# A routing table in one product, comparisons on three engines, and the expert steps paired from the second on

### What is the reference?

```python
t = rmsnorm(x, norm_scale)
g = einsum('bth,eh->bte', t, gate_w) + gate_b
top_vals, top_idx = top_k(g, 4)
route_w = softmax(top_vals)
comb = einsum('nke,nk->ne', one_hot(top_idx, 16), route_w)
h = einsum('nh,ech->nec', t_flat, mlp1_w) + mlp1_b      # 192 -> 768, glu and linear halves
a = swiglu(h)                                           # -> 384
y = einsum('nec,ehc->neh', a, mlp2_w) + mlp2_b          # 384 -> 192
return x + einsum('neh,ne->nh', y, comb)
```

### Which lines change?

The table is built once: the low one-hot carries the token's number plus one (`lo_val`), the high one-hot is plain, and `ps_rows` is 45 columns wide and no longer 90; an empty slot is a zero. ScalarE's eight multiplications of the high one-hot are gone. The 32 low comparisons are dealt out as 19 to VectorE, 5 to GpSimd (before: 22 and 10) and 8 to ScalarE, which does each as a Square and a Relu. Of the four `bias2`, the first moves from ahead of the products to between the 16th and the 17th, together with the second. VectorE does all four `add_bias2` ahead of the first `copy_xT`. TensorE's step 0 stands alone; then come 22 pairs (1,2) to (43,44), where before there were 22 pairs (0,1) to (42,43) and a single step 44.

```diff
-            for c in range(POOL_EVERY - 1, PAIRS, POOL_EVERY):
-                g.tensor_scalar(lo_hot[:, c, :], iota_s[:, :], pos_lo[:, c:c + 1], None,
-                                ALU.is_equal).then_inc(s_hot_pool, 1)
+            for c in range(BY_POOL, K * POOL_TILES, K):
+                g.tensor_scalar(lo_val[:, c, :], iota_s[:, :], pos_lo[:, c:c + 1], token_no[:, c // K:c // K + 1],
+                                ALU.is_equal, ALU.mult).then_inc(s_hot_pool, 1)
...
-            act.wait_ge(s_hi, 1)
+            def squared(i):
+                c = K * i + BY_ACT
+                if i >= 2:
+                    act.wait_ge(s_hot_act, i - 1)
+                a.activation(square[:, i % 2, :], iota_s[:, :], ACT.Square, bias=pos_lo[:, c:c + 1],
+                             scale=-1.0).then_inc(s_square, 1)
+
+            def number_where_zero(i):
+                act.wait_ge(s_square, i + 1)
+                a.activation(lo_val[:, K * i + BY_ACT, :], square[:, i % 2, :], ACT.Relu, bias=token_no[:, i:i + 1],
+                             scale=minus_no[:, i:i + 1]).then_inc(s_hot_act, 1)
+
+            act.wait_ge(s_pos, 1)
+            squared(0)
             for i in range(TILES):
-                c = slice(K * i, K * i + K)
-                a.activation(hi_val[:, c, 0, :], hi_val[:, c, 1, :], ACT.Copy,
-                             scale=token_id[:, i:i + 1]).then_inc(s_hi_val, 1)
+                if i + 1 < TILES:
+                    squared(i + 1)
+                number_where_zero(i)
+                if i in (2, TILES - 1):
+                    n = int(i > 2)
+                    act.wait_ge(s_cT, n + 1)
+                    a.activation(combT[:, 4 * n:4 * n + 4, :], ps_cT[n], ACT.Copy, scale=ALPHA).then_inc(s_cTc, 1)
...
-            d.tensor_copy(get_row[:, :], ps_rows[:, 0:MT]).then_inc(s_table, 1)
-
-            link(d.tensor_scalar(pad_now[:, :], ps_rows[:, MT:2 * MT], -SKIP, SKIP, ALU.mult, ALU.add))
-            d.tensor_tensor(put_row[:, :], pad_now[:, :], ps_rows[:, 0:MT], ALU.add).then_inc(s_table, 1)
+            d.tensor_scalar(get_row[:, :], ps_rows, -1.0, 0.0, ALU.add, ALU.max).then_inc(s_table, 1)
+
+            link(d.tensor_scalar(pad_now[:, :], ps_rows, 0.5, SKIP, ALU.is_lt, ALU.mult))
+            d.scalar_tensor_tensor(out=put_row[:, :], in0=ps_rows, scalar=-1.0, in1=pad_now[:, :],
+                                   op0=ALU.add, op1=ALU.add).then_inc(s_table, 1)
...
+            for q in range(4):
+                add_bias2(q)
             for j in range(XTS):
                 copy_xT(j)
-                add_bias2(j)
...
-            bias2(0)
-
...
             for c in range(PAIRS):
+                if c == PAIRS // 2:
+                    bias2(0)
+                    bias2(1)
...
-                ins = t.matmul(ps_rows, lo_hot[:, c, :], hi_val[:, c, :, :],
+                ins = t.matmul(ps_rows, lo_val[:, c, :], hi_hot[:, c, :],
                                start=(c == 0), stop=(c == PAIRS - 1))
...
-            for q in range(1, 4):
-                bias2(q)
+            bias2(2)
+            bias2(3)
...
-            for j in range(0, MT, 2):
-                pair = range(j, min(j + 2, MT))
-                for m in pair:
+            up_128(0)
+            turn_x(2)
+            up_64(0)
+            numbers(0, 2)
+            for j in range(1, MT, 2):
+                for m in (j, j + 1):
                     up_128(m)
                     if m + 2 < MT:
                         turn_x(m + 2)
-                    if m >= 3:
+                    if m == 2:
+                        down(0)
+                    elif m >= 4:
                         down(m - 3)
-                for m in pair:
+                for m in (j, j + 1):
                     up_64(m)
...
-            down(MT - 3)
-            down(MT - 2)
-            down(MT - 1)
+            for j in range(MT - 3, MT):
+                down(j)
```

More of the change, by code:

```diff
@@ L63 @@
 REST = 4
-POOL_EVERY = 3
+BY_POOL, BY_ACT, POOL_TILES = 1, 3, 5
 def audio_tower_kernel(nc, x, tok_w, tok_b, qkv_w, qk_b, v_b, norm_scale, gate_w, gate_b,
@@ L102, in audio_tower_kernel @@
         iota_s = sb("iota_s", [TT, SLOTS], F16)
-        token_id = sb("token_id", [TT, TILES])
+        token_no = sb("token_no", [TT, TILES])
+        minus_no = sb("minus_no", [TT, TILES])
+        square = sb("square", [TT, 2, SLOTS])
         lower = sb("lower", [E, TILES, E], F16)
@@ L184, in audio_tower_kernel @@
         lo = x_sb[:, o:o + nl // 2]
-        lo_hot = x_sb[0:TT, o:o + nl // 2].bitcast(F16).rearrange("p (c s) -> p c s", c=PAIRS)
+        lo_val = x_sb[0:TT, o:o + nl // 2].bitcast(F16).rearrange("p (c s) -> p c s", c=PAIRS)
         glu = [lo[:, c * I:(c + 1) * I] for c in (0, 1)]
@@ L191, in audio_tower_kernel @@
         hi = tokw[:, o:o + nr]
-        hi_val = tokw[0:TT, o:o + nr].bitcast(F16).rearrange("p (c v m) -> p c v m", c=PAIRS, v=2)
+        hi_hot = tokw[0:TT, o:o + nr // 2].bitcast(F16).rearrange("p (c m) -> p c m", c=PAIRS)
         act_a = [hi[:, c * I:(c + 1) * I] for c in (0, 1)]
@@ L217, in audio_tower_kernel @@
         ps_cnt = bank[5][0:E, 0:TT]
-        ps_rows = bank[6][0:SLOTS, 0:2 * MT]
+        ps_rows = bank[6][0:SLOTS, 0:MT]
         ps_cT = [bank[n][0:E, 0:4 * TT].rearrange("p (c t) -> p c t", c=4) for n in (0, 1)]
@@ L303, in audio_tower_kernel @@
         s_hi = sem("s_hi")
-        s_hi_val = sem("s_hi_val")
+        s_hot_act = sem("s_hot_act")
+        s_square = sem("s_square")
         s_hot = sem("s_hot")
@@ L435, in _ @@
             g.iota(int_sb[:, 0, :], pattern=[[1, 160]], base=0, channel_multiplier=0).then_inc(s_iotas, 1)
-            g.iota(int_sb[:, 1, 0:TILES], pattern=[[TT, TILES]], base=0, channel_multiplier=1).then_inc(s_iotas, 1)
+            g.iota(int_sb[:, 1, 0:TILES], pattern=[[TT, TILES]], base=1, channel_multiplier=1).then_inc(s_iotas, 1)
             def root(i):
@@ L597, in _ @@
             a.activation(ev[:, :, :], dv[:, :, :], ACT.Exp).then_inc(s_ev, 1)
-            for n in range(2):
-                act.wait_ge(s_cT, n + 1)
-                a.activation(combT[:, 4 * n:4 * n + 4, :], ps_cT[n], ACT.Copy, scale=ALPHA).then_inc(s_cTc, 1)
-            act.wait_ge(s_hi, 1)
-            for i in range(TILES):
-                c = slice(K * i, K * i + K)
-                a.activation(hi_val[:, c, 0, :], hi_val[:, c, 1, :], ACT.Copy,
-                             scale=token_id[:, i:i + 1]).then_inc(s_hi_val, 1)
+            def squared(i):
[10 more added lines that the diff above has]
+            squared(0)
+            for i in range(TILES):
+                if i + 1 < TILES:
[5 more added lines that the diff above has]
+                    a.activation(combT[:, 4 * n:4 * n + 4, :], ps_cT[n], ACT.Copy, scale=ALPHA).then_inc(s_cTc, 1)
             a.activation(fold_1[:, :], fold_1[:, :], ACT.Silu)
@@ L664, in _ @@
             d.tensor_copy(iota_s[:, :], int_sb[0:TT, 0, 0:SLOTS])
-            d.tensor_copy(token_id[:, :], int_sb[0:TT, 1, 0:TILES])
+            d.tensor_copy(token_no[:, :], int_sb[0:TT, 1, 0:TILES])
+            d.tensor_scalar(minus_no[:, :], int_sb[0:TT, 1, 0:TILES], -1.0, None, ALU.mult)
             d.tensor_copy(iota_c[:, :], int_sb[0:E, 0, 0:MT])
@@ L834, in _ @@
             link(d.tensor_copy(pos_hi, pos_i[:, 2, :]))
-            d.tensor_tensor(hi_val[:, :, 1, :], pos_hi.unsqueeze(2).to_broadcast([TT, PAIRS, MT]),
+            d.tensor_tensor(hi_hot[:, :, :], pos_hi.unsqueeze(2).to_broadcast([TT, PAIRS, MT]),
                             iota_s[:, 0:MT].unsqueeze(1).to_broadcast([TT, PAIRS, MT]),
@@ L842, in _ @@
             d.tensor_scalar(ended[:, :], iota_c[:, :], cnt_c[:, 0:1], None, ALU.is_ge).then_inc(s_ended, 1)
-            for c in [c for c in range(PAIRS) if c % POOL_EVERY < POOL_EVERY - 1]:
-                d.tensor_scalar(lo_hot[:, c, :], iota_s[:, :], pos_lo[:, c:c + 1], None,
-                                ALU.is_equal).then_inc(s_hot, 1)
+            for i in range(TILES):
+                for c in (K * i, K * i + 2) if i < POOL_TILES else (K * i, K * i + 1, K * i + 2):
+                    d.tensor_scalar(lo_val[:, c, :], iota_s[:, :], pos_lo[:, c:c + 1], token_no[:, i:i + 1],
+                                    ALU.is_equal, ALU.mult).then_inc(s_hot, 1)
             dve.wait_ge(s_own, 1)
@@ L1091, in _ @@
             for c in range(PAIRS):
+                if c == PAIRS // 2:
+                    bias2(0)
+                    bias2(1)
                 if c % K == 0:
[L1094 to L1097, removed]
-                ins = t.matmul(ps_rows, lo_hot[:, c, :], hi_val[:, c, :, :],
+                    if c == 0:
+                        pe.wait_ge(s_hi, 1)
+                    i = c // K
+                    pe.wait_ge(s_hot, 2 * (i + 1) + max(i + 1 - POOL_TILES, 0))
+                    pe.wait_ge(s_hot_act, i + 1)
+                    pe.wait_ge(s_hot_pool, min(i + 1, POOL_TILES))
+                ins = t.matmul(ps_rows, lo_val[:, c, :], hi_hot[:, c, :],
```

(24 more changed lines are left out.)

### What did one profiled run look like?

The page is one execution under the profiler, slowest core; times in us unless marked ns, Lnnn a source line. Parts: engine busy times, 40 slices in busy tenths (PEclk is TensorE's granted clock), DMA queues, the critical chain, the costliest instruction groups (busy, mean ns, idle before and its releaser), DMA issues.

```text
span 270.3 us, 6093 instructions
## 1 busy us (share of the span) xinstructions
PE 238.3 (88%) x1950; PEld 221.0 (82%) x1950; DVE 164.0 (61%) x575; ACT 113.4 (42%) x201; POOL 159.4 (59%) x169
## 2 busy tenths in 40 slices
PE   4789999998657899999999999999999999999700
PEld 3679999998544789999999999999999999999500
DVE  1122365667789137777777777777777777778400
ACT  0101222224207703755555555566655565553200
POOL 5002245446579772367887687776767775826382
PEclk9999999999755559999999999999999999999855
DMA  7999999999961046033443344432333343412100
GB/s 262 275 356 260 385 260 359 202 324 207 302 170 14 26 119 173 21 65 62 72 71 62 53 63 73 63 60 54 59 64 60 47 64 56 68 20 29 12 0 0
DMA packets 22984, 33.08 MB, mean 122 GB/s; under 512 B 7234, under 2 KB 15930, under 8 KB 22954
## 3 DMA queue, kind: packets, MB, share of 16 engines
q1 hardware_dynamic: 12654, 21.47, 28.2%
q0 software_dynamic: 8640, 9.24, 20.5%
q10 hardware_dynamic: 1660, 1.98, 2.4%
HBM read 27.93 MB, written 6.21 MB: 126 GB/s over the span
## 4 chain that ended last, share of the span: by engine, by line
PE 72%; DMA 10%; POOL 5%; issue 3%; DVE 3%; ACTq 3%; POOLq 1%; ACT 0%; SPq 0%
PE bank L1130 24%; PE bank L1154 15%; PE bank L1140 12%; PE bank L924 7%; DMA b_comb<-in_b 6%; PE bank L1115 4%; POOL x_sb L488 3%; DMA out<-ln_all,put_row 2%; POOL out L507 2%; PE bank L970 2%; PE bank L962 2%; PE bank L979 1%; PE bank L1014 1%; PE bank L996 1%; DMA xg_all<-t_rows,get_row 1%
## 5 line engine op out<-in xcount | busy, mean ns | idle before, releaser
L507 POOL DMA_INDIRECT out<-ln_all,put_row x45 | 71.6, 1591 | 37.7 <-SPq L394 20.0
L1130 PE MATMUL bank<-hn_all,x_sb 128*128 128x128 f32 x540 | 71.2, 283 | 0.8
L1130 PEld LDWEIGHTS bank<-hn_all,x_sb 128*128 128x128 f32 x540 | 66.8, 197 | 4.4 <-issue 4.2
L623 ACT COPY x_sb<-w_sb 128x1158 f32 x45 | 51.8, 1158 | 21.6 <-DVE x_sb L880 18.4
L492 POOL DMA_INDIRECT xg_all<-t_rows,get_row x45 | 45.2, 1003 | 20.5 <-issue 10.7
L1154 PE MATMUL bank<-w_sb,tokw 128*128 x270 | 52.6, 331 | 1.6 <-ACT ln_all L635 1.6
L873 DVE TENSOR_SCALAR x_sb<-bank,x_sb 128x128 f32<-128x128 f32 x135 | 38.9, 343 | 19.5 <-PE bank L1140 19.5
L1154 PEld LDWEIGHTS bank<-w_sb,tokw 128*128 128x128 f32 x270 | 43.6, 192 | 2.4 <-issue 2.2
L629 ACT ACTIVATE x_sb<-x_sb 128x384 f32<-128x384 f32 x45 | 23.5, 523 | 38.6 <-DVE x_sb L873 37.3
L880 DVE TENSOR_SCALAR x_sb<-bank,x_sb 128x128 f32<-128x128 f32 x135 | 38.6, 341 | 0.0
L924 PE MATMUL bank<-tokw,x_sb 128*120 128x192 f32 x176 | 32.7, 345 | 4.6 <-DMA x_sb<-in_x 4.6
(11 more groups left out here) (147 smaller groups left out, 217.5 us busy)
## 6 DMA issues: line engine op xcount, KB each, us to landing
w_sb<-in_w SPq DMA_DIRECT2D x24, 384.0 KB, 13.4
x_sb<-in_x SPq DMA_DIRECT2D x7, 660.0 KB, 10.9
w_sb<-in_w SPq DMA_DIRECT2D x16, 288.0 KB, 13.1
t_rows<-hn_all SPq DMA_DIRECT2D x8, 90.0 KB, 3.2
xg_all<-t_rows,get_row POOLq DMA_INDIRECT x45, 3.0
out<-h SPq DMA_DIRECT2D x1, 720.0 KB, 5.3
out<-ln_all,put_row POOLq DMA_INDIRECT x45, 3.5
tokw<-in_tok_w ACTq DMA_DIRECT2D x1, 480.0 KB, 5.8
```

What stands on the lines that cost most here:

```text
L507: g.indirect_dma_start(out=out_rows, out_offset=bass.IndirectOffsetOnAxis(ap=put_row[:, m:m + 1], axis=0), in_=ysb[m % YS], in_offset=None ...
L623: a.copy(stage[j % STAGES], w_sb[:, bass.ds(number[j] * WE, STAGE)]).then_inc(s_stage, 1)
L1130: t.matmul(outs[p][:, m * SLOTS:(m + 1) * SLOTS], w[:, p * I + m * 128:p * I + (m + 1) * 128], xT[j % XTS][:, 0, :], start=(m == 0), stop= ...
```

### How fast was the old version?

| what | us |
|---|---|
| median of 3 runs | 273.76 |
| the profiled execution, its own time | 272.07 |
| its span | 270.3 |
| TensorE matmul busy | 238.3 (88%) |
| VectorE busy | 164.0 (61%) |
| GpSimd busy | 159.4 (59%) |
| ScalarE busy | 113.4 (42%) |

### What was expected?

GpSimd, not TensorE, was taken to set the end from the first scatter on. The first result 2.4 us later, cut by later slack, gave 1.8 us on 273.76: 275.5 us predicted, range 272.4 to 277.9.

### Faster or slower?

Run time went up by 1.1%.

The changed kernel is slower by one to two per cent. In the first comparison it took 1.0114 times the time of the kernel before, with a 95% interval of 1.0058 to 1.017; in a second one 1.0166 (1.0116 to 1.0215). The medians of ten runs each, 278.51 against 274.08 us, lie further apart than the first ratio: some executions of either kernel are disturbed and slower, and the ratios leave them out while the medians hold them. The profiled execution took 278.98 us, that of before 272.07; this pair of traces, too, lies further apart than the ratios, so the traces are read here for where the time goes, the ratios for how much it is.

What follows compares the result with a forecast made beforehand.

Steps and rivals of the forecast that it cites:

- a move within 1%: Whole kernel: a time within 1% of before, given a chance of 0.56; faster by over 1% had 0.15, slower 0.29.
- GpSimd's chain of gathers and scatters sets the end: Expert part: from the first scatter on GpSimd sets the end; a step costs it a gather and scatter, about 3.2 us.
- what counts is when the first scatter starts: Head of expert part: the first scatter, at 112.95 us before, follows ScalarE's copy of the first result at 108.91.
- the first result comes later because step 0 stands alone: First expert step: TensorE waits 1 to 1.5 us before step 0's second product; result copied near 111.3, 2.4 us later.
- some 0.8 us later: Routing table: it and the gathers behind it come some 0.8 us later, after two `bias2` ahead of the last products.
- the last 16 products: Table on TensorE: they begin near 89.6 us, take 0.1 to 0.135 us each and end between 91.2 and 91.8.
- The eight bias products: Table on TensorE: two `bias2` stand ahead of the last 16 products and take 2.8 us.
- Cut by what slack the later steps leave: Scatters after the first: they shift by most of the first result's 2.4 us, cut by later slack to 1.8 us.

### Why was the prediction nearly right?

The forecast was 275.5 us, a loss of 1.8 us on 273.76, with a range of 272.4 to 277.9; by the ratio of the first comparison (1.0114) the change costs 3.1 us, which makes 276.9. By that of the second (1.0166) it would be 278.3, just outside the range. The direction held, and so did the mechanism in the main: an engine at 59% sets the end, and the new pairing starts its chain late. The size was too small. The likeliest outcome named, a move within 1%, was missed: both ratios are above 1.01, a loss that had been given a chance of 0.29, though the interval of the first (1.0058 to 1.017) leaves a move within 1% open.

**The main cause.** The new pairing of TensorE's expert steps, with step 0 alone ahead, makes the first results late, and with them the first scatters; from there on GpSimd's chain runs to the end without making the delay good. Put alone into the kernel before, the pairing gave 1.0173 times its time (1.0085 to 1.0261). In the changed kernel the first scatter moved from 112.95 us of the span to 116.94; with the old pairing put back and all the rest left as changed, it came at 113.55, and the last scatter at 264.60 where it was 263.60 before and 270.48 with the change. That kernel took 275.0 us against 273.44, over too few runs for an interval. So neither the new table nor the early additions cost anything like the loss.

**That GpSimd's chain of gathers and scatters sets the end, not TensorE at 88% busy: right, and shown.** With eight idle comparisons on GpSimd ahead of the first scatter of the kernel before, that scatter came 2.8 us later and the kernel took 1.0% longer (2.7 us; 1.5 to 4.0 by the interval), while the last result was no later (255.99 us against 256.62). The slack behind it can be read in either trace. In the kernel before, every result was ready at least 3.5 us before its scatter began, and from the second on at least 2.2 us before the gather that also waits for it; in the changed kernel the last result is copied at 262.77 us, and the last scatter starts at 270.48. The page of the kernel before seems to say otherwise, with 72% of its chain on TensorE. That chain goes over to TensorE at the scatter of 246.11, which it hands to the copy of 245.49 (ScalarE's, GpSimd's, ScalarE's rows, kernel before):

```profile
236.32 0.42 ACT L635 ACTIVATE ln_all<-bank,xg_all 128x192 f32<-128x192 f32 x1 [0.66 <-PE bank L1154]
246.11 1.56 POOL L507 DMA_INDIRECT out<-ln_all,put_row  x1 [0.30 <-ACT ln_all L635]
245.49 0.42 ACT L635 ACTIVATE ln_all<-bank,xg_all 128x192 f32<-128x192 f32 x1 [1.17 <-PE bank L1154]
```

Counted in order, that scatter is the 38th and the copy of 245.49 the 41st: its own result was copied at 236.32, 9.4 us before it began. The chain at the end of the changed kernel's span shows what this engine waits for when it is not at work:

```profile
254.91 3.25 DMA out<-ln_all,put_row
258.31 0.49 issue
258.80 0.22 POOLq L505
259.02 3.15 DMA out<-ln_all,put_row
```

A scatter at the border of two experts waits for its predecessor to land: 4.1 us from one start to the next (254.91, 259.02), where scatters without such a wait follow each other in 1.86 us (268.62, 270.48). In the Trainium skill, Perfetto Trace Analysis, section "DMA Instruction — SWDGE (GPSIMD)", the profiler's end of such an instruction is the end of descriptor generation and not of the data's movement. By that rule a scatter's busy time is not its cost at a border, and the trace agrees: the instruction shows 1.55 us there, its landing is 3.2 us after its start.

**That what counts is when the first scatter starts: too narrow.** In the changed kernel, ScalarE's copy of step 0's result was moved ahead of step 1's activation and of a weight copy. The first scatter then came at 113.27, only 0.3 us later than before, and still the kernel took 1.0135 times the time of before (1.0087 to 1.0183). The results of steps 1 to 4 were 3.4 to 5.0 us late as ever, and the next gather waits for that of step 1; so the second scatter came 2.4 us late and the last 3.3. The first few results count, not the first alone.

**That the first result comes later because step 0 stands alone: right, and under-sized.** I had 111.3 us for its copy on ScalarE, 2.4 us later than before; it was 112.89, 4.0 us later. The steps were the expected ones. The fourth turned block now comes behind step 1's first part, VectorE copies it before it clips step 0 (clip at 105.31, before 102.87), TensorE waits 1.41 us before step 0's second product (1 to 1.5 expected), and ScalarE's fixed order puts step 1's activation and a weight copy of 1.16 us ahead of the copy. The last is the largest: with that one copy moved ahead in the changed kernel, the first result came at 109.23.

Two terms were missing in the sum. The early additions to the residual start its write to HBM at 94.17 us, among the gathers (before: 102.90); TensorE stood 1.01 us for the third one. And its granted clock stayed low for longer, in the windows (sum columns: PE, PEld, DVE, ACT, POOL busy, then clock, DMA share, GB/s) of the changed kernel:

```profile
98.00:100.00 2.00, 1.34 (x7) 1.04 (x5) 0.00 (x0) 0.00 (x0) 1.70 (x2) 0.50 0.93 273
100.00:102.00 2.00, 1.65 (x12) 1.32 (x14) 0.42 (x1) 0.00 (x0) 1.39 (x3) 0.50 0.47 150
102.00:104.00 2.00, 2.00 (x14) 1.78 (x13) 0.00 (x0) 0.00 (x0) 1.46 (x2) 0.56 0.46 131
104.00:106.00 2.00, 2.00 (x20) 2.00 (x19) 1.03 (x4) 0.00 (x0) 0.00 (x0) 1.00 0.31 70
```

The clock is at 0.50 (1.2 GHz) up to 102 us and at 1.00 (2.4 GHz) from 104; before the change it was at 0.74 over 100 to 102 us and at 1.00 from 102, and TensorE had been busy from 98 us on, where it is now busy for 1.34 and 1.65 of 2 us. Taking both away gave nothing back in time, however: with the additions put back in their old places, the write began at 104.26 us, the clock was at 0.81 over 100 to 102 us and at 1.00 after, and the kernel still took 1.0204 times the time of before (1.0135 to 1.0274). The first scatter was only 0.65 us earlier (116.29); TensorE now waited 1.07 us for an addition instead.

**The table "some 0.8 us later": right in its reason, 0.5 us in size.** The reason given was that two groups of products with the second bias now stand between the first 16 and the last 16 products of the table. Counted from the start of the large comparison on VectorE, the table came after 8.55 us before (82.16 to 90.71) and after 9.09 us now (81.66 to 90.75). The eight bias products stood in the way, for 2.91 us as expected (2.8). Two errors went against each other: the last 16 products took 0.79 us and not 1.6 to 2.2, as 45 columns at 0.05 us each are much cheaper than I had read off the products with 90 (0.1 to 0.135 us); and GpSimd's comparison with two operations took 0.92 us (3.69 us for four), where I had gone by one operation's 0.65.

**"Cut by what slack the later steps leave": wrong.** By the forecast, less of the delay would be left at the end than at the first scatter. Nothing was cut. The stretch from the first to the last scatter grew instead: 150.65, 151.05 and 151.57 us in three traces with the old pairing, 153.11 to 153.65 us in four with the new. In the changed kernel the scatters and the waits share the growth about equally: 72.9 us in scatters where it was 71.6, and 23.9 us in what the waits have beyond the usual 0.3 where it was 22.5. The pairing as such does not explain it. In the kernel that copies step 0's result first the pairing is the new one, yet 2.0 of its 3.0 us lie between the first scatter and the second; from the second to the last it took 148.4 us, about what the kernel before took with its late scatter (148.3), against 147.4 before and 149.6 to 150.0 in the other three with the new pairing. Where these 1 to 3 us come from was not settled. The timed ratios can't tell it either: the changed kernel at 1.0166 and the one with the late scatter alone at 1.01 have overlapping intervals.

### What carries over to other kernels?

Look for the engine whose chain is unbroken up to the end, not for the one with the largest busy share, and check a chain that the profile infers against which result each instruction needs: here GpSimd, at 59%, ran over 150 us without waiting for a result that was late, and what counted was how early its first scatters could start. To test such a reading, delay the start of that chain alone with idle work and see whether the end follows.

When a pipeline's first step is pulled forward on one engine, the fixed order of the others must be pulled along. TensorE gave step 0 its own turn, but VectorE still copied four turned blocks first and ScalarE still served step 1 first, and the result came 4 us later and not sooner. The steps behind the first count as well: with only the copy of step 0's result pulled forward, the first scatter was early and the second was not, and no gain in time is shown.

### What did the runs show of the hardware that had not been expected?

Beside a 720 KB write that started at 94.17 us, the gathers issued from 94 to 99 us landed 3.6 to 6.2 us after their start; with the write put off to 104.26 us, the gathers of the same stretch took 2.8 to 3.6 us. A comparison of 120x128 elements on GpSimd cost 0.60 us with one operation beside the expert steps, where VectorE was busy for 80% of the time with other work (4.81 us for eight), and 0.92 us with a second operation and a second column operand while VectorE did the same kind of comparisons; which of the two differences costs the 0.3 us no run separates. A scatter instruction on GpSimd takes 1.59 us as a rule, but one in the trace of before took 1.96 us and six in that of the changed kernel 1.77 to 1.95 us, and the profile gives no reason.
